# Token weights in the slot rows, applied to expert outputs; two queues at the end; the last expert passed on block by block

### Which function is being tuned?

```python
def _moe(x, Wr, W1, b1, W2, b2):                      # T = 2048 tokens, D = 128, E = 8 experts, FF = 512
    capacity = max(1, int(T * CAPACITY_FACTOR / E))   # 320
    probs_full = jax.nn.softmax(xt @ Wr, axis=-1)
    topv, topi = jax.lax.top_k(probs_full, TOPK)      # TOPK = 2
    topv = topv / jnp.sum(topv, axis=-1, keepdims=True)
    onehot = jax.nn.one_hot(topi, E, dtype=x.dtype)
    rank = jnp.cumsum(onehot, axis=0)
    keep = (rank <= capacity).astype(x.dtype) * onehot
    w = jnp.einsum('tk,tke->te', topv, keep)
    h = jax.nn.gelu(jnp.einsum('td,edf->etf', xt, W1) + b1[:, None, :], approximate=False)
    y = jnp.einsum('etf,efd->etd', h, W2) + b2[:, None, :]
    return jnp.einsum('te,etd->td', w, y)
...
h = _layernorm(x) * (1 + ca) + sa
x = x + ga * attention(h)            # 16 heads of 8, causal, rotary; x is [4, 512, 128]
h = _layernorm(x) * (1 + cb) + sb
x = x + gb * moe(h)
```

### Which lines change?

The weights of a token's two experts are written into the spare numbers of its row before the row is sent, so the weights of the slots come with the rows. A mask, `choice`, picks the first or the second weight for each slot, and DVE multiplies the expert's output by it after the bias. At the end the two halves are only added, gated and added to x, all on DVE. SyncE loads the first halves and ScalarE's queue the second; the stores alternate between the two. The last expert's output is formed, biased, weighted and scattered block by block (5 parts instead of 2), each block in a bank of its own. TensorE waits for the bias (`bias_done`) and no longer for the finished output (`y_done`).

```diff
+def out_parts(e):
+    parts = OUT_TILES if e < E - 1 else [range(n, n + 1) for n in range(SB)]
+    return [(len(OUT_TILES) * e + i, tiles) for i, tiles in enumerate(parts)]
 # order of the last batch's stages
-TAIL_CHAIN = {..., "logit": 14, "rank": 16.9, "send": 17, "gap": 19}
+TAIL_CHAIN = {..., "logit": 14, "gap": 15.5, "rank": 16.9, "weight": 16.95, "send": 17}
...
+        def out_ps(e, lo, hi):
+            if e == E - 1:
+                return ps[:, (HALVES * PAIRS + lo) % (HALVES * PAIRS + MISCB), 0:D].unsqueeze(1)
+            i = lo in OUT_TILES[1]
+            return ps_y[:, i, lo - OUT_TILES[i][0]:hi - OUT_TILES[i][0], :]
...
-        wtop = sb("wtop", [P, B, NT, TOPK])
+        choice = sb("choice", [P, SB, TOPK])
+        w_both = sb("w_both", [P, SB, TOPK])
+        w_slot = [sb(f"w_slot{i}", [P, SB]) for i in range(3)]
...
+        def bring_back(queue, k):
+            for i in range(2):
+                queue.wait_ge(returned[i], 16 * SB * E // 2)
+            for b in range(B):
+                queue.dma_start(back[b][:, k], back_dram[k * T + b * S:k * T + (b + 1) * S, :]
+                                .rearrange("(n p) d -> p n d", p=P)).then_inc(back_ld[b][k], 16)
+        def send_out(queue, first):
+            for b in range(first, B, 2):
+                queue.wait_ge(out_done, b + 1)
+                queue.dma_start(out[b].rearrange("(n p) d -> p n d", p=P), x_sb[:, b * NT:(b + 1) * NT, :]
+                                ).then_inc(out_st, 16)
 # SyncE
-            for b in range(B):
-                for k in range(TOPK):
-                    sp.dma_start(back[b][:, k], back_dram[...]...).then_inc(back_ld[b][k], 16)
-            for b in range(B):
-                ...
-                sp.dma_start(out[b]..., x_sb[:, b * NT:(b + 1) * NT, :]).then_inc(out_st, 16)
+            bring_back(sp, 0)
+            send_out(sp, 0)
 # GpSimd: constants, the send, the scatters, the end
+                link(pool.memset(choice[:, 0:first, 0], 1.0))
+                link(pool.memset(choice[:, first + 1:SB, 1], 1.0))
...
                     pool.wait_ge(h2_done, NT * b + hi)
+                    pool.wait_ge(weight_done, NT * b + hi)
...
-                for n in range(SB):
-                    pool.wait_ge(y_done, 2 * e + (n in OUT_TILES[1]) + 1)
-                    pool.indirect_dma_start(...)
-            for b in range(0, B, 2):
-                pool.wait_ge(mix_1, b + 1)
-                link(pool.tensor_tensor(mix[:, b], mix[:, b], bc[:, b, 3, :]..., ALU.mult))
-                pool.tensor_tensor(x_sb[...], x_sb[...], mix[:, b], ALU.add).then_inc(mix_p, 1)
+                for part, tiles in out_parts(e):
+                    pool.wait_ge(y_done, part + 1)
+                    for n in tiles:
+                        pool.indirect_dma_start(...)
 # TensorE, output(e)
-                for i, tiles in enumerate(OUT_TILES):
-                    if e:
-                        pe.wait_ge(y_done, 2 * (e - 1) + i + 1)
+                for part, tiles in out_parts(e):
+                    if e and part < 2 * (e + 1):
+                        pe.wait_ge(bias_done, part - 1)
 # ScalarE, the end
-            for b in range(B):
-                act.wait_ge(back_ld[b][0], 16)
-                for i in range(NT):
-                    last = nc.scalar.activation(mix[:, b, i, :], back[b][:, 0, i, :], ACT.Copy,
-                                                scale=wtop[:, b, i, 0:1])
-                last.then_inc(mix_0, 1)
+            act.wait_ge(y_done, 2 * (E - 1) + SB)
+            bring_back(act, 1)
+            send_out(act, 1)
+            act.wait_ge(out_st, 16 * B)
 # VectorE: weights of a batch (or of one tile of the last batch)
+                    w0, w1 = (h2[b % 2][:, lo:hi, D + 1 + k] for k in range(TOPK))
+                    link(nc.vector.tensor_scalar(wsum[:, lo:hi], gap_e[:, b, lo:hi], 1.0, None, ALU.add))
+                    link(nc.vector.reciprocal(w0, wsum[:, lo:hi]))
+                    nc.vector.tensor_tensor(w1, w0, gap_e[:, b, lo:hi], ALU.mult).then_inc(weight_done, n)
 # VectorE, gather(e)
+                link(nc.vector.tensor_tensor(w_both[:, :, :], xs[e % 2][:, :, D + 1:D + 1 + TOPK], choice[:, :, :], ALU.mult))
+                link(nc.vector.tensor_reduce(w_slot[e % 3][:, :], w_both[:, :, :], AX.X, ALU.add))
                 nc.vector.tensor_tensor(dst[:, e, :], xs[e % 2][:, :, D], kadd[:, :], ALU.add).then_inc(dst_done, 1)
 # VectorE, biased(e)
-                for i, tiles in enumerate(OUT_TILES):
-                    dve.wait_ge(y_full, 2 * e + i + 1)
-                    nc.vector.tensor_tensor(y_sb[...], ps_y[i], b2_bc[...], ALU.add).then_inc(y_done, 1)
+                for part, tiles in out_parts(e):
+                    dve.wait_ge(y_full, part + 1)
+                    y, shape = y_sb[e % 2][:, tiles[0]:tiles[-1] + 1, :], [P, len(tiles), D]
+                    nc.vector.tensor_tensor(y, out_ps(e, tiles[0], tiles[-1] + 1), b2_bc[...], ALU.add).then_inc(bias_done, 1)
+                    dve.wait_ge(bias_done, part + 1)
+                    nc.vector.tensor_tensor(y, y, w_slot[e % 3][:, tiles[0]:tiles[-1] + 1].unsqueeze(2).broadcast_to(shape),
+                                            ALU.mult).then_inc(y_done, 1)
 # VectorE, the end
-                dve.wait_ge(back_ld[b][1], 16)
-                dve.wait_ge(mix_0, b + 1)
-                for i in range(NT):
-                    last = nc.vector.scalar_tensor_tensor(mix[:, b, i, :], back[b][:, 1, i, :], wtop[:, b, i, 1:2],
-                                                          mix[:, b, i, :], ALU.mult, ALU.add)
-                last.then_inc(mix_1, 1)
-                if b % 2:
-                    ...
+                tiles = x_sb[:, b * NT:(b + 1) * NT, :]
+                for k in range(TOPK):
+                    dve.wait_ge(back_ld[b][k], 16)
+                link(nc.vector.tensor_tensor(back[b][:, 0], back[b][:, 0], back[b][:, 1], ALU.add))
+                link(nc.vector.tensor_tensor(back[b][:, 0], back[b][:, 0],
+                                             bc[:, b, 3, :].unsqueeze(1).broadcast_to([P, NT, D]), ALU.mult))
+                nc.vector.tensor_tensor(tiles, tiles, back[b][:, 0], ALU.add).then_inc(out_done, 1)
```

More of the change, by code:

```diff
@@ L69 @@
 FILL_PARTS = len(FILL_AT)
-TAIL_CHAIN = {"otr": 0, "ontr": 2, "oproj": 4, "ln2": 6, "norm2": 9, "h2tr": 12, "logit": 14, "rank": 16.9, "send": 17,
-              "gap": 19}
+TAIL_CHAIN = {"otr": 0, "ontr": 2, "oproj": 4, "ln2": 6, "norm2": 9, "h2tr": 12, "logit": 14, "gap": 15.5, "rank": 16.9,
+              "weight": 16.95, "send": 17}
 TAIL_LAG = 3
@@ L118, in schedule @@
             put(g, OTR_SLOTS[q], ("otr", b, q))
-        at = (24, 27, 32, 40, 64, 67, 72, 74, 75) if b < B - 2 else (15, 18, 23, 29, 43, 48, 53, 55, 56)
-        for n, stage in zip(at, ("ontr", "oproj", "ln2", "norm2", "h2tr", "logit", "gap", "rank", "send")):
+        at = (24, 27, 32, 40, 64, 67, 72, 74, 75, 75) if b < B - 2 else (15, 18, 23, 29, 43, 48, 53, 55, 56, 56)
+        for n, stage in zip(at, ("ontr", "oproj", "ln2", "norm2", "h2tr", "logit", "gap", "rank", "weight", "send")):
             put(g, n, (stage, b, 0, NT))
-        put(g, at[-1] + 2, ("weight", b))
     items = start
@@ L146, in schedule @@
             for stage, at in TAIL_CHAIN.items() for q in range(NT)]
-    return items + [it for _, it in sorted(tail)] + [("weight", B - 1)]
+    return items + [it for _, it in sorted(tail)]
 SCHEDULE = schedule()
@@ L204, in block_kernel @@
         ps_hid = [ps[:, 2 + 2 * i:4 + 2 * i, 0:HALF] for i in range(2)]
-        ps_y = [ps_misc[:, i, 0:len(t) * D].rearrange("p (n d) -> p n d", d=D) for i, t in enumerate(OUT_TILES)]
+        ps_y = ps_misc.rearrange("p i (n d) -> p i n d", d=D)
+        def out_ps(e, lo, hi):
[3 more added lines that the diff above has]
+            return ps_y[:, i, lo - OUT_TILES[i][0]:hi - OUT_TILES[i][0], :]
         def misc(key):
@@ L312, in block_kernel @@
         back = [carve(i * TOPK * S, TOPK * S, ("p (k n d) -> p k n d", {"k": TOPK, "d": D})) for i in range(B)]
-        mix = carve(B * TOPK * S, B * S, ("p (a n d) -> p a n d", {"a": B, "d": D}))
         x_ld = [sem(f"x_ld{b}") for b in range(B)]
@@ L362, in block_kernel @@
         y_full, y_done, dst_done = sem("y_full"), sem("y_done"), sem("dst_done")
-        mix_0, mix_1, mix_p, mix_d = sem("mix_0"), sem("mix_1"), sem("mix_p"), sem("mix_d")
+        weight_done, bias_done = sem("weight_done"), sem("bias_done")
+        out_done = sem("out_done")
         CONSTS = 7
@@ L482, in _ @@
                     load_w2(e + 1)
-            for i in range(2):
-                sp.wait_ge(returned[i], 16 * SB * E // 2)
-            for b in range(B):
-                for k in range(TOPK):
-                    sp.dma_start(back[b][:, k], back_dram[k * T + b * S:k * T + (b + 1) * S, :]
-                                 .rearrange("(n p) d -> p n d", p=P)).then_inc(back_ld[b][k], 16)
-            for b in range(B):
```

(53 more changed lines are left out.)

### What does the profiler show before the change?

How to read it: one execution, slowest core, us unless ns; L and a number is a source line. 1 busy time by engine, 2 the same in 40 slices (tenths; PEclk the granted TensorE clock), 3 DMA queues, 4 the chain that set the end, 5 groups by cost and what they waited for, 6 DMA issues and landing times. The chain is left out here.

```text
span 371.7 us, 6745 instructions
## 1 busy us (share of the span) xinstructions
PE 261.1 (70%) x2526; PEld 164.7 (44%) x2526; DVE 224.3 (60%) x568; ACT 149.2 (40%) x217; POOL 161.6 (43%) x199
## 2 busy tenths in 40 slices
PE   2736438976888687988978988752179999999000
PEld 2213213422344334345444433332079999999000
DVE  5525966969576865976968583276345555531055
ACT  3042223743655536446755375511043333323050
POOL 5364900044701749351405351767201665667522
PEclk9979657988799988899998998965579999999655
DMA  5059777040549242557001004201340444311182
GB/s 183 0 178 171 184 187 104 3 131 2 151 121 136 68 131 78 145 127 120 4 3 37 24 4 142 82 7 38 95 129 2 134 128 144 126 58 40 42 242 85
DMA packets 38463, 35.18 MB, mean 95 GB/s; under 512 B 4379, under 2 KB 34692, under 8 KB 38432
## 3 DMA queue, kind: packets, MB, share of 16 engines
q1 hardware_dynamic: 33856, 24.91, 28.5%
q0 software_dynamic: 3712, 9.07, 7.5%
q10 hardware_dynamic: 864, 0.79, 0.7%
HBM read 18.06 MB, written 16.92 MB: 94 GB/s over the span
## 5 line engine op out<-in xcount | busy, mean ns | idle before, releaser
L942 ACT ACTIVATE probs<-ps 128x1024 f32<-128x1024 f32 x80 | 81.2, 1024 | 75.5 <-PE ps L680 72.0
L1091 DVE TENSOR_REDUCE mx<-ps 128x2 f32<-128x768 f32 (+1 forms) x96 | 79.1, 863 | 10.7 <-PE ps L680 9.9
L634 POOL DMA_INDIRECT back_dram<-probs,dst x40 | 41.8, 1045 | 45.6 <-DVE probs L1226 33.2
L779 PE MATMUL ps<-probs,v_sb 128*32 128x256 f32 (+3 forms) x512 | 52.4, 486 | 0.7 <-ACT probs L942 0.7
L680 PE MATMUL ps<-halves 64*128 64x128 bf16 (+2 forms) x640 | 52.2, 244 | 0.0
L626 POOL DMA_INDIRECT slot_dram<-h,slot x32 | 32.0, 999 | 37.8 <-DVE slot L1182 29.2
L672 PE MATMUL ps<-stack_q,stack_k 50*128 50x512 bf16 (+3 forms) x256 | 33.9, 325 | 14.1 <-DMA stack_q<-neg_t 7.4
L977 ACT ACTIVATE probs<-ps,b_t 128x640 f32<-128x640 f32 x32 | 25.4, 795 | 39.8 <-PE ps L852 38.9
L672 PE MATMUL ps<-stack_k,stack_q 48*128 48x512 bf16 (+3 forms) x256 | 34.3, 330 | 5.7 <-DVE mx L1091 2.9
L680 PEld LDWEIGHTS ps<-halves 64*128 64x128 bf16 x640 | 31.3, 103 | 15.7 <-issue 5.0
L866 PE MATMUL ps<-rope_s,probs 128*128 128x128 f32 x320 | 37.1, 275 | 0.2 <-ACT probs L977 0.2
(11 more groups left out here) (158 smaller groups left out, 423.2 us busy)
## 6 DMA issues: line engine op xcount, KB each, us to landing
piece_k<-piece SPq DMA_DIRECT2D x24, 128.0 KB, 2.4
slot_dram<-empty POOLq DMA_DIRECT2D x8, 330.0 KB, 3.8
probs<-slot_dram SPq DMA_DIRECT2D x8, 330.0 KB, 3.6
piece_q<-piece SPq DMA_DIRECT2D x18, 128.0 KB, 2.4
stack_q<-piece_q SPq DMA_DIRECT2D x6, 384.0 KB, 6.5
stack_k<-piece_k SPq DMA_DIRECT2D x6, 384.0 KB, 9.3
back_dram<-empty POOLq DMA_DIRECT2D x8, 256.0 KB, 3.6
rope_c<-in_L_ffn_W SPq DMA_DIRECT2D x8, 256.0 KB, 3.7
```

What stands on the lines that cost most here:

```text
L634: pool.indirect_dma_start(back_dram[:, :], bass.IndirectOffsetOnAxis(ap=dst[:, e, n:n + 1], axis=0), y_sb[e % 2][:, n, :], None, bounds_ch ...
L779: last = nc.tensor.matmul(ps_o[VW * j:VW * (j + 1), kc * P:S], v_sb[b % 2][:, kc, h, :], probs[:, g % 2, u, a, col:col + w], start=(kc == ...
L942: nc.scalar.activation(probs[:, g % 2, u, :, :], pair(it), ACT.Exp, scale=SCALE).then_inc(exp_done, 1)
L1091: last = nc.vector.tensor_reduce(mx[g % 2][:, :, j, tiles - 1], to[:, :, col:col + tiles * P], AX.X, ALU.max)
```

### What were the times without the change?

| | before |
|---|---|
| time, median of 3 runs | 378.51 us (377.45 to 378.56) |
| the profiled execution: its time, its span | 373.56 us, 371.7 us |
| busy PE, DVE, ACT, POOL | 261.1, 224.3, 149.2, 161.6 us |
| chain that ended last, output matmuls L866 | 10% of the span |
| chain that ended last, hidden matmuls L852 | 7% |
| chain that ended last, final DVE multiply and add L1248 | 2% |
| HBM read and written | 18.06 MB, 16.92 MB |

### Faster or slower?

The kernel now needs 1.0% less time.

The changed kernel takes 0.9899 of the time of the kernel before, with a 95% interval of 0.9856 to 0.9942: 1.0% faster. Applied to the 378.51 us of before that is 374.7 us (373.1 to 376.3), against a forecast of 375.5 (373.6 to 377.6). The single times of both kernels spread over some 10 us: 20 runs of the changed kernel have a median of 370.37 us (366.69 to 375.24), 20 runs of the kernel before, beside it, 377.46 us (370.86 to 381.25). The ratio leaves out slow runs, those over 1.5% above the fastest of the same kernel, and is closer to 1 than the ratio of these two medians, 0.981.

The account below looks back on a forecast made before the run. The prediction took PE to bound the experts and the pool queue to limit sends and scatters, with the time won in the tail. Its terms, -3.4 + 0.3 + 0.1 = -3.0 us, gave 375.5 us, range 373.6 to 377.6.

Parts of the forecast that it names:

- The train of scatters: Pool queue, end of expert stage: multiply costs 0.52 us, block-by-block passing returns 0.52; slower scatters could add 0.3 us.
- The added 0.3: Pool queue, end of expert stage: the multiplies could slow the scatters by some tenths, +0.3 us.
- The sends of token rows: Pool queue's sends also wait for three small DVE operations; weights ready just in time, 0 to +0.3 us.
- DVE's chain in the tail: Final stretch: DVE ends 2.15 us after the last loads at 361.8, at 363.9 instead of 367.35: -3.4 us.
- The second queue gains little: Loads at the end: they move 2 MB as before, so two queues gain little; last pair in at about 361 to 362.
- The last store keeps its 4.35 us: End of the kernel: the last store still takes 4.35 us after DVE ends, giving a span of 371.7 us.
- The sum: Whole kernel: -3.4 + 0.3 + 0.1 = -3.0 us, thus 375.5 us.
- The step that TensorE keeps its pace: Expert stage: PE, which bounds the experts, keeps its pace, as it now waits for the bias alone.
- The strongest way to the other side: Multiplies hold each scatter they meet 0.5 us, stores delay loads until 364: +2 us train, +2 us tail, 379.5 us; slower 0.05.

### Why was the prediction right, and where it missed?

The kernel became 1.0% faster (ratio 0.9899, 0.9856 to 0.9942), and the main cause is what follows the last scatter of expert outputs: this stretch fell from 22.37 us to 17.40 (17.70 in a second profile), because ScalarE and GpSimd no longer compute in it. DVE's chain of final operations fell from 11.67 to 8.31 us: the operations that GpSimd's work had held up by 3.1 us and a wait for ScalarE of 1.3 us are gone, and DVE has about 1.0 us more work of its own. The time from DVE's last add to the end fell from 4.35 to 2.76 us, as GpSimd's drain no longer ends last.

With the weights applied before the scatter and nothing else of the change but that DVE does all of the final work, the stretch was 18.55 us; with only the second queue and the block-by-block passing of the last expert it was 23.25 us. So the gain lies in the first part. How it divides between the weights and GpSimd's absence is not shown, as no run takes GpSimd out of the end while the weights are still applied there. An estimate from the rows of the kernel before: DVE would win back the 3.1 us and the 1.6 us at the end, and pay 2.8 us for four more operations of 0.69 us, so the stretch would be some 1.9 us shorter, not 5.0.

**The train of scatters: two effects that cancel.** The forecast was that the multiply ahead of the first of 15 back-to-back scatters costs an estimated 0.52 us and the block-by-block passing gives 0.52 back, and it put 0.3 us on top for slower scatters. This held. The last scatter stood 5.06 us after the last matmul's start before and 5.15 after. Without the block-by-block passing it was 5.66, without the multiply 4.56: the multiply costs 0.6 us, the passing gives 0.5. The added 0.3 was not needed, as each scatter kept its 1.28 us.

**The sends of token rows: 0 to +0.3 us.** The weights were in time. First to last send of the last batch took 10.34 us before and 10.27 after, and the loads of the slots followed the last send by 2.59 and 2.50 us. The change cost nothing here.

**DVE's chain in the tail: -3.4 us.** The size was right: DVE's last add ended 18.02 us after the last scatter before and 14.65 after, -3.37. The reason given was not, in two places. The forecast let the last pair of loads land at 361.8, 12.5 us after the last scatter, and put one block of 2.15 us behind it. In fact the pair landed 11.5 us after the last scatter, 0.97 us before DVE came to it; the chain is twelve operations of 0.69 us without a wait. And it took 2.1 us a block as the cost of DVE's multiply-adds in the kernel before, where the first block took 1.14 us. The rest was GpSimd: three multiply-adds that ran beside its operations took 1.35 to 1.41 us each, 0.34 to 0.35 us otherwise, and ended 0.15 us behind them. That the two ways of counting meet within 0.1 us is chance. On a single queue the loads did show, by waits of 0.55 and 1.45 us ahead of the second batch.

**The second queue gains little.** Right: with one queue the stretch was 17.79 us instead of 17.4 to 17.7, and 18.55 us with one queue and the last expert in two parts. The Trainium skill, DMA: Bandwidth & Descriptors, section Issuing engines are not separate DMA queues, says that DMAs of all issuing engines run on the same 16 DMA engines, and that issuing from several saves only the time that the issuing takes. By that, the loads should be in hardly sooner; the traces agree: issuing took 2.0 and 2.1 us on two queues and 5.5 to 6.5 us on one, but the eighth load landed 9.4 to 9.7 us after the first was issued on two queues and 9.8 to 10.8 us on one. They show a cost too: where ScalarE needs the first half of a batch alone, in the kernel before with two queues, its first step began 1.0 us later, as the two halves now arrive closer together.

**"The last store keeps its 4.35 us": this step failed.** It took the time from DVE's last add to the end for the store's. SyncE, which waits for the store, was through 2.51 us after that add, at 369.86; the rest was GpSimd, whose drain at the end of the program takes 5.96 to 5.98 us from its last instruction, which had ended at 365.49. Two runs show it. A memset of 0.10 us on GpSimd behind DVE's last add, in the changed kernel, put 6.35 us between that add and the end instead of 2.76. And the kernel before, with GpSimd finishing batches 0 and 1 instead of 0 and 2, had 2.73 us there instead of 4.35. With the change GpSimd's last instruction is the last scatter, its drain ends over 10 us before the end, and the 1.6 us won by it were not in the forecast's sum of -3.0.

**The sum.** The stretches that can be told apart give +0.1 for the train, about -0.2 for the sends and -5.0 (or -4.7) for the tail, together about -5 us, where -3.0 was forecast; the measured ratio is -3.8 us, with an interval of -5.4 to -2.2, and the medians of all runs lie 7.1 us apart. A sum of -5 us would be 373.5, at the very edge of the stated range of 373.6 to 377.6, so that the measured 374.7 came so close to 375.5 is in part luck. In eight profiles the first full ScalarE step of the expert stage started anywhere from 270.8 to 280.8 us, and over 9 us apart even among the five with the changed code up to there. From there to the last matmul it was about 69.0 us in the three kernels with the old code, and 69.0 (two) or 70.8 to 70.9 (three) in the five with the new one. The step that TensorE keeps its pace, as it waits for the bias alone, held in these two. In the three long ones the granted clock went from 0.50 to 1.00 (1.2 to 2.4 GHz) only 4.9 to 5.0 us after that ScalarE step, in the five others 0.4 to 1.5 us before it. Whether the change makes the longer value likelier, and what part of the difference in the single times lies ahead of the tail, stays open: neither the profiles nor the runs resolve 1 us there.

**The strongest way to the other side** was that the multiplies hold up each scatter by 0.5 us and the stores the loads until 364. Neither was seen: every scatter from expert 5 on took 0.97 us, and DVE didn't wait for a load behind the first pair. The last loads were in 11.5 us after the last scatter, where 364 would have been 14.7.

### What carries over to other kernels?

In a tail, ask of every engine when its last instruction ends, and what the end of the program costs it, and not only which chain of data ends last: here GpSimd needed 6 us after its last instruction, so work on it in the last 6 us before the final store had landed was not free. Ask too what runs beside it: DVE's multiply-adds of 0.34 us took 1.35 us and more beside GpSimd's operations, so work handed to GpSimd to relieve DVE gave little back here. Work that each element needs once is cheaper where an engine has slack (DVE in the expert stage) than in the last serial stretch, but if it stands ahead of a saturated queue it is paid in full, 0.6 us here. Where single profiles differ by several us in parts that a change doesn't touch, compare stretches from a common event (here the last scatter) rather than spans.

### What did the runs show of the hardware?

- GpSimd's drain at the end of the program ended 5.96 to 5.98 us after its last instruction in all eight profiles, whether that was an indirect DMA, a 128x512 operation or a memset of one column. The drains of SyncE and ScalarE behind the last store took 0.01 us. The Trainium skill, VectorE: DVE Perf Modes, section The DRAIN you can't avoid, gives about 12 ns as constant for the drains that open and close a program, on all five engines; for GpSimd the measurement here differs, and decides.
- DVE's multiply-adds of 128x128 took 0.34 to 0.35 us. Each of the ten in three profiles that took 0.97 to 1.42 us ran beside a 128x512 operation of GpSimd and ended 0.15 us after it.
- The expert stage took one of two lengths, 68.95 to 68.98 or 70.81 to 70.88 us, in eight profiles. In the five short ones the granted clock was back at 1.00 0.4 to 1.5 us before the stage's first full ScalarE step, in the three long ones 4.9 to 5.0 us after it.
- Loads of 256 KB on two queues land closer together. In the kernel before, with the two halves of each batch put on two queues, those of batch 0 were in 0.5 us apart, on one queue 0.8 us; the first of them came 3.7 us after the first issue instead of 2.7.
